# A four-layer attention and state kernel: the group norm's root on another engine, a reordered state stage and a new merge of two streams

**Profiler page.** One profiled execution on the slowest core, in us unless ns is written; L12 is line 12 of the kernel. 1 busy time (PEld: TensorE's weight loads), 2 busy tenths in 40 slices (PEclk: granted clock), 3 DMA queues, 4 the chain that ended last, 5 costly groups with the idle time before them and its releaser, 6 DMA issues.

```text
span 1164.3 us, 18366 instructions
## 1 busy us (share of the span) xinstructions
PE 914.1 (79%) x6608; PEld 660.2 (57%) x6608; DVE 684.2 (59%) x2145; ACT 663.0 (57%) x1409; POOL 132.5 (11%) x114
## 2 busy tenths in 40 slices
PE   3989989899999997465388997979998988934525
PEld 2656666677766564243155665758786755623413
DVE  2678747365545667638465795654635356683653
ACT  1668746578878874021055784666978796711201
POOL 4000110120011000131320000012010100003021
PEclk9799989999999998677578898999999998967856
DMA  8001404250113030031040012232302110304000
GB/s 263 1 1 45 122 1 87 73 150 17 42 53 114 1 92 1 0 91 37 0 145 1 1 46 49 66 93 96 71 7 54 45 33 1 91 0 91 0 1 18
DMA packets 33256, 61.16 MB, mean 53 GB/s; under 512 B 4272, under 2 KB 25264, under 8 KB 30672
## 3 DMA queue, kind: packets, MB, share of 16 engines
q1 hardware_dynamic: 26800, 36.73, 13.3%
q0 software_dynamic: 5936, 21.63, 5.5%
q10 hardware_dynamic: 432, 1.64, 0.4%
HBM read 51.20 MB, written 8.78 MB: 52 GB/s over the span
## 4 chain that ended last, share of the span: by engine, by line
PE 53%; DVE 22%; ACT 11%; issue 5%; POOL 5%; DMA 3%; SPq 0%; POOLq 0%; DVEq 0%
PE psL L643 14%; PE psB L732 9%; PE psL L650 7%; ACT pq L997 5%; PE psL L788 5%; PE psA L719 5%; PE psO L750 5%; ACT pt L1007 4%; POOL gr L603 4%; DVE stk L1404 4%; DVE pq L1253 3%; PE psA L704 3%; PE psL L671 3%; DVE psA L1244 2%; DVE stk L1407 2%
## 5 line engine op out<-in xcount | busy, mean ns | idle before, releaser
L997 ACT ACTIVATE pq<-pq,rmax 128x256 f32<-128x256 f32 (+1 forms) x640 | 326.2, 554 | 50.3 <-DVE rmax L1253 48.3
L1253 DVE CUSTOM_DVE_ANT_0 pq<-psA,pm 128x256 f32<-128x256 f32 (+1 forms) x512 | 230.9, 488 | 157.7 <-PE psA L704 145.7
L732 PE MATMUL psB<-ident,pq 128*128 128x128 f32 x1536 | 249.4, 289 | 19.0 <-ACT pt L1007 18.0
L1007 ACT ACTIVATE pt<-psB 128x512 f32<-128x512 f32 x384 | 229.1, 600 | 56.1 <-PE psB L732 55.0
L732 PEld LDWEIGHTS psB<-ident,pq 128*128 128x128 f32 x1536 | 178.9, 146 | 87.6 <-ACT pt L1007 43.1
L643 PE MATMUL psL<-actT,place 128*128 128x256 f32 x448 | 116.8, 416 | 11.1 <-DMA place<-in_W_w_co 5.5
L750 PE MATMUL psO<-pt,pm 128*32 128x128 f32 (+1 forms) x2048 | 109.0, 344 | 7.0 <-ACT pt L1007 6.9
L643 PEld LDWEIGHTS psL<-actT,place 128*128 128x128 f32 x448 | 90.8, 210 | 31.9 <-issue 10.9
L551 POOL TENSOR_TENSOR rstd<-veps,mhalf 128x2 f32<-128x2 f32 x28 | 21.6, 773 | 738.2 <-DVE veps L1193 590.3
L704 PE MATMUL psA<-stk 96*128 96x256 bf16 (+1 forms) x512 | 98.5, 275 | 2.6 <-DMA stk<-scr_q 2.6
L671 PE MATMUL psL<-ident,tok 128*128 128x128 f32 x160 | 31.0, 325 | 81.3 <-DVE tok L1199 71.7
(11 more groups left out here) (142 smaller groups left out, 1164.7 us busy)
## 6 DMA issues: line engine op xcount, KB each, us to landing
stk<-scr_v SPq DMA_DIRECT2D x8, 1024.0 KB, 9.4
place<-in_W_w POOLq DMA_DIRECT2D x4, 1024.0 KB, 6.5
place<-in_W_m POOLq DMA_DIRECT2D x4, 1024.0 KB, 6.6
scr_q<-stk SPq DMA_DIRECT2D x8, 384.0 KB, 2.8
stk<-scr_q SPq DMA_DIRECT2D x8, 384.0 KB
stk<-scr_q SPq DMA_DIRECT2D x8, 256.0 KB
place<-in_W_w_qkv POOLq DMA_DIRECT2D x2, 768.0 KB, 6.4
scr_kc<-stk SPq DMA_DIRECT2D x4, 384.0 KB, 2.7
```

The costliest lines, as they stand in the source:

```text
L732: mm = pe.matmul(t[:, j * P:j * P + P], p[:, j * P:j * P + P], ident[:, :], is_transpose=True, start=(j == 0), stop=True, skip_group_check ...
L997: ins = act.activation(p[:, j * keys:j * keys + keys], p[:, j * keys:j * keys + keys], ACT.Exp, bias=z.rmax[:, col:col + 1], scale=-1.0)
L1007: act.activation(pt_tile(r, i % 4), psB[n % T_RING][:, :], ACT.Copy).then_inc(p_full.sem, 1)
L1253: ins = dve.tensor_tensor_reduce(pq_tile(q)[:, j * keys:j * keys + keys], s[:, j * keys:j * keys + keys], low, 1.0, -NEG, ALU.add, ALU.min ...
```

**Starting point.**

| what | value |
|---|---|
| median of 3 runs | 1166.03 us (1162.93 to 1169.74) |
| profiled execution, its own time | 1166.13 us |
| its span | 1164.3 us |
| PE busy | 914.1 us (79%) |
| DVE (VectorE) busy | 684.2 us (59%) |
| ACT (ScalarE) busy | 663.0 us (57%) |
| POOL (GpSimd) busy | 132.5 us (11%) |
| mean granted PE clock | 0.886 |
| chain that ended last | PE 53%, DVE 22%, ACT 11%, issue 5%, POOL 5%, DMA 3% |

**Reference program.**

```python
# end of the third layer
x = out + hidden_state
x = (x - mu) * rsqrt(var + 1e-6) * gamma + beta
# the last layer ("state stage")
xa = _ln(x, ln1_w, ln1_b)
sx = concatenate([state[:, 1:2] - xa[:, :1], xa[:, :-1] - xa[:, 1:]])
xxx = tanh((xa + sx * maa_x) @ maa_w1)          # five mixes of width 32
xxx = einsum('blfd,fde->blfe', xxx, maa_w2)
xk, xw, xv, xr, xg = xa + sx * (maa_stack + xxx)
w = exp(-exp(time_decay + tanh(xw @ td_w1) @ td_w2))
r, k, v, g = xr @ Wr.T, xk @ Wk.T, xv @ Wv.T, silu(xg @ Wg.T)
out = scan over time of s = k v + w s           # 32 heads of 8
og = (out - mean) / sqrt(var + 1e-5) * gn_w + gn_b   # the group norm, per head
x1 = x + og * g @ Wo.T                          # then a channel-mix block
```

**Modification.** The group norm's root is a square root on ACT with a reciprocal on VectorE, in place of GpSimd's power. The mixes and projections of the state stage come in the order MIDDLE. The norm at the end of the third layer takes four fused instructions on VectorE in place of two and two row-wide ones. The weight lk stays in SBUF and is no longer loaded into a shared place, and the loads of that place are issued at another step. On ACT, two copies of a shift column stand ahead of the norm beside them. TURNS is another list of the same form.

```diff
+MIDDLE = ("f2", "f1", "r4.v", "r3", "f3", "f0", "r4", "r4.r", "f4", "r4.k", "r4.g")
 SHIFT = ["n4", "N4", "n5", "N5"] \
-    + ["r0", "r1", "f2", "r4.v", "f1", "r3", "r4", "f3", "r4.r", "f0", "r4.k", "f4", "r4.g", "r5"] + ...
+SHIFT = ["n4", "N4", "n5", "N5", "r0", "r1", *MIDDLE, "r5", "r6", ...
 TURNS = (
...
-          (("lq", "lk", "lv", "lo"), ("r", "k", "v", "g")))
+          (("lq", "lv", "lo"), ("r", "k", "v", "g")))
...
 # GpSimd
-                if it == 0 and last("n1"):
+                if it == 0 and z.s == 0:
                     load(1, 0)
...
-                yield "R9"
-                pool.wait_ge(z.gv_ok.sem, z.gv_ok.at(it, 1))
-                pool.tensor_tensor(z.gr[:, :], z.gs[:, :], mhalf[:, :], ALU.pow).then_inc(z.gr_ok.sem, 1)
+                yield "r5"
+                if last("r5") and it + 1 < B // STREAMS:
+                    load(2, 0, (it, "g"))
...
                 if last("r15") and it + 1 < B // STREAMS:
-                    load(2, 0, (it, "g"))
                     load(1, 0, (it, "fr"))
 # TensorE
...
-                for k, (f, n) in enumerate(((2, "v"), (1, None), (3, "r"), (0, "k"), (4, "g"))):
...
+                for step in MIDDLE:
+                    yield step
+                    if step in MIX_OF:
+                        pe.wait_ge(z.xm_ok.sem, z.xm_ok.at(it, MIXED.index(MIX_OF[step]) + 1))
+                    if step[0] == "f":
+                        mixed(int(step[1]))
+                    elif step == "r3":
+                        decay_in()
+                    elif step == "r4":
+                        decay_out()
+                    else:
+                        if step == "r4.v":
+                            weights(it, 2, 1)
+                        feats(it, z, step[3], W[step[3]], 0, z.xm[:, MIX_OF[step]])
 # ScalarE
...
                 act.activation(z.t0, z.t1, ACT.Square).then_inc(z.gq_ok.sem, 1)
+                yield "R9"
+                act.wait_ge(z.gv_ok.sem, z.gv_ok.at(it, 1))
+                act.activation(z.gr[:, :], z.gs[:, :], ACT.Sqrt).then_inc(z.gr_ok.sem, 1)
 # VectorE
...
-                lk(normalise(it, z, 4, z.res[1]))
-                for n, op in (("gamma", ALU.mult), ("beta", ALU.add)):
-                    dst = z.res[0] if n == "beta" else z.tok
-                    lk(dve.tensor_tensor(c2(dst[:, :]), c2(z.tok[:, :]),
-                                         row(n).rearrange("p (o f) -> p o f", o=1).broadcast_to([P, C, H]), op))
+                for c in range(C):
+                    at = slice(c * H, c * H + H)
+                    ins = dve.scalar_tensor_tensor(out=z.tok[:, at], in0=z.res[1][:, at], scalar=z.mv[:, 2 * c:2 * c + 1],
+                                                   in1=row("gamma"), op0=ALU.subtract, op1=ALU.mult)
+                lk(ins)
+                dve.wait_ge(z.ln_rstd.sem, z.ln_rstd.at(it, 5))
+                for c in range(C):
+                    at = slice(c * H, c * H + H)
+                    ins = dve.scalar_tensor_tensor(out=z.res[0][:, at], in0=z.tok[:, at], scalar=z.rstd[:, c:c + 1],
+                                                   in1=row("beta"), op0=ALU.mult, op1=ALU.add)
+                lk(ins)
...
                 dve.wait_ge(z.gr_ok.sem, z.gr_ok.at(it, 1))
+                lk(dve.reciprocal(z.gs[:, :], z.gr[:, :]))
                 for c in range(C):
-                    ins = dve.tensor_tensor(rows(z.t1, c), rows(z.t1, c), spread(z.gr[:, :], c), ALU.mult)
+                    ins = dve.tensor_tensor(rows(z.t1, c), rows(z.t1, c), spread(z.gs[:, :], c), ALU.mult)
```

More of the change, by code:

```diff
@@ L68 @@
           ["n3", "N3", "t3", "h3.0", "h3.1", "h3.2", "h3.3", "o3h"], []]
-SHIFT = ["n4", "N4", "n5", "N5"] \
-    + ["r0", "r1", "f2", "r4.v", "f1", "r3", "r4", "f3", "r4.r", "f0", "r4.k", "f4", "r4.g", "r5"] + ["r6", "R6", "r7", "R7", "r8", "r9", "R9", "r10", "r11", "n6", "N6"] \
-    + ["r12", "r13", "r14", "r15"]
+MIDDLE = ("f2", "f1", "r4.v", "r3", "f3", "f0", "r4", "r4.r", "f4", "r4.k", "r4.g")
+SHIFT = ["n4", "N4", "n5", "N5", "r0", "r1", *MIDDLE, "r5", "r6", "R6", "r7", "R7", "r8", "r9", "R9", "r10", "r11",
+         "n6", "N6", "r12", "r13", "r14", "r15"]
 ATTEND = [once(a) for a in range(4)]
@@ L146, in place_steps @@
         pair = range(it * STREAMS, it * STREAMS + STREAMS)
-        for name in ("n1", "n2", "x2", "n3", "x3", "r15"):
+        for name in ("n2", "x2", "n3", "x3", "r5", "r15"):
             at[it, name] = max(pair, key=lambda b: where[b, name])
@@ L200 @@
 LNS = 7
-MIXED = (2, 1, 3, 0, 4)
+MIXED = [int(n[1]) for n in MIDDLE if n[0] == "f"]
+MIX_OF = {"r4.v": 2, "r3": 1, "r4.r": 3, "r4.k": 0, "r4.g": 4}
 RES = ("ao", "co", "mo", "lo", "no", "go")
@@ L369, in build @@
         rvec = sb("rvec", NRV)
-        mhalf = sb("mhalf", 64)
+        mhalf = sb("mhalf", 2)
         s_mul, s_low = sb("s_mul", 512), sb("s_low", 512)
@@ L550, in power @@
                 pool.wait_ge(z.ln_var.sem, z.ln_var.at(it, l + 1))
-                pool.tensor_tensor(z.rstd[:, :], z.veps[:, :], mhalf[:, 0:2], ALU.pow).then_inc(z.ln_rstd.sem, 1)
+                pool.tensor_tensor(z.rstd[:, :], z.veps[:, :], mhalf[:, :], ALU.pow).then_inc(z.ln_rstd.sem, 1)
             def added(it, z, n):
@@ L814, in batch @@
                 yield "xk2"
-                weights(it, 2, 0)
+                pe.wait_ge(w_keep.sem, len(KEEP) * 16)
                 feats(it, z, "kc", W["lk"], 0, z.ctxT)
@@ L819, in batch @@
                 yield "xk3"
-                pe.wait_ge(w_keep.sem, len(KEEP) * 16)
                 t = lin(it, z, "gk")
@@ L833, in batch @@
                 yield "q2"
+                weights(it, 2, 0)
                 feats(it, z, "lq", W["lq"], 0, z.actT, after="xT")
@@ L869, in mixed, with decay_in, decay_out @@
                     mm.then_inc(lin_full.sem, 1)
-                for k, (f, n) in enumerate(((2, "v"), (1, None), (3, "r"), (0, "k"), (4, "g"))):
[L872 to L882, removed]
+                def decay_in():
                     t = lin(it, z, "t1")
                     feat(t[:, 0:S], W["td1"], 0, z.xm[:, 1]).then_inc(lin_full.sem, 1)
-                    yield "r4"
+                def decay_out():
                     t = lin(it, z, "t2", "t1")
@@ L1089, in batch @@
                 yield "r0"
-                normed(it, z, "ln5", "xl1_w", "xl1_b", z.xa[:, :, 1:S + 1])
                 act.wait_ge(z.st_in.sem, z.st_in.at(it, 2))
                 shifted_in(z, 1)
+                normed(it, z, "ln5", "xl1_w", "xl1_b", z.xa[:, :, 1:S + 1])
                 yield "r1"
@@ L1095, in batch @@
                 act.activation(z.xxx.rearrange("p c t -> p (c t)"), t[:, :], ACT.Tanh).then_inc(lin_act.sem, 1)
[L1096 to L1114, removed]
+                def decay():
+                    t = full(it, z, "t2")
+                    for i in range(2):
+                        ins = act.activation(z.wT[:, i, :], t[:, i * S:i * S + S], ACT.Exp, bias=vec("decay", i))
+                    ins.then_inc(lin_act.sem, 1)
+                    act.wait_ge(lin_act.sem, LIN_OUT[z.b(it), "t2"])
+                    w = z.wT.rearrange("p c t -> p (c t)")
+                    act.activation(w, w, ACT.Exp, scale=-1.0).then_inc(z.w_ok.sem, 1)
@@ new lines, in batch @@
+                for step in MIDDLE:
+                    yield step
+                    if step in ("r4.v", "r4.r", "r4.k"):
+                        dst = {"v": z.vT, "r": z.rT, "k": z.kT}[step[3]]
+                        plain(it, z, step[3], dst.rearrange("p c t -> p (c t)"))
+                    elif step == "r3":
+                        t = full(it, z, "t1")
+                        act.activation(z.td, t[:, 0:S], ACT.Tanh).then_inc(lin_act.sem, 1)
+                    elif step == "r4":
+                        decay()
+                    elif step == "r4.g":
+                        t = full(it, z, "g")
+                        act.activation(z.g2, t[:, :], ACT.Tanh, scale=0.5).then_inc(z.g_th.sem, 1)
@@ L1121, in batch @@
                 yield "r12"
+                shifted_in(z, 0)
                 normed(it, z, "ln6", "xl2_w", "xl2_b", z.xa[:, :, 1:S + 1])
-                shifted_in(z, 0)
                 yield "r13"
```

**Predicted.** The prediction took the kernel to be bound by latency where the change acts, and summed 1166 - 34 (root) + 3 (loading back) - 3 (shorter norm) - 2 (mixes) - 1 (clock) to 1129 us, 8 in 10 between 1112 and 1145.

**After the run.** Faster: a run takes 7.3% less time than it did.

The kernel after takes 1081.45 us (1079.45 to 1083.71, 4 runs); the kernel before took 1167.88 us on the same chip. The ratio is 0.9266 [0.9229, 0.9304], so 86 us are gone, where 37 were forecast. Beside the experiments the kernel before took 1164.6 and 1165.6 us, so differences between kernels of different groups of runs are uncertain by some 3 us. The profiled execution has a span of 1081.8 us and a mean granted PE clock of 0.918 (before: 0.886).

A forecast was written before the change was run, and what follows sets the result against it.

The forecast's parts named there:

- The root: In the four group norms, replacing GpSimd's 10.5 us power by about 2.1 us saves some 8.5 us each, 34 us in all.
- the clock: In the stretches of the powers that vanish, a denser run may win a little through PE's granted clock: 1 us.
- The table loads: On ACT, 1.28 us ahead of each root, and four loads back of 1.28 us, partly hidden: 3 us lost.
- The shorter norm: First norm of the state stage loses two row-wide passes: about 1.2 us saved per batch, 3 us counted in all.
- The list of turns: The new merge of the two streams, unreadable from the rows: 0 on average with the moved loads, plus or minus 12 us.
- The order of mixes: In the state stage, spacing the mixes from their projections spares PE a few waits, 2 us in all.
- The rival: New merge exposes table loads or VectorE waits in many attention tiles, losing over 40 us: about 1175 us; slower given 0.02.

**Why the prediction was right in its direction and wrong in its size.**

**What was forecast.** 1129 us, between 1112 and 1145: 34 us for the group norm's root, less 3 for table loads, small sums for the rest, and nothing on average for the new list of turns. The kernel took 1081.45 us, 31 us below the lower bound.

**The root: right, and a little too small.** The step was that VectorE's wait for GpSimd's 10.5 us power lies on the path in all four group norms, and that about 2.1 us take its place each time. It held, with 1.4 us in place of the 2.1. VectorE's wait went from 42.6 to 3.3 us with 2.2 us of reciprocals added, 37.1 us. With the power put back alone into the kernel after, it took 1118.0 us, 36.6 more. With the root alone moved in the kernel before, it took 1118.1 us, 46.5 less; the surplus lies in a stretch of attention without any root, where the same 2738 matmuls took 375.9 in place of 386.4 us at a mean granted clock of 0.97 in place of 0.94. The forecast counted 1 us for the clock, and looked for it in the stretches of the powers.

**The table loads: too dear.** The forecast charged a table load to each root and another 3 us for loading back. There are indeed 25 loads of 1.28 us where there were 17, but three of the four ahead of the roots were over before the variances were there, so that VectorE waits 3.3 us in all four together. What loading back costs was not measured by itself. The Trainium skill, page "ScalarE: Activation LUTs", section "What ACT_TABLE_LOAD costs", puts a load at about 1283 ns, and the trace has 1283 ns for each. That section of the Trainium skill adds about 1380 ns of drain to every switch to a different set; the trace of the kernel after shows no such gap, as in its tail an ACTIVATE ended at 1070.06 us, a load ran from 1070.08 to 1071.36, and the next ACTIVATE began at 1071.38.

**The shorter norm: its size is not settled.** It was to give 3 us, 1.2 at each of the four places less what is hidden. What VectorE still does behind the norm's root fell from 2.2 to 0.9 us (402.55 to 404.74 us before, 393.95 to 394.83 after). With it, the moved weight loads and the shift columns undone together, the kernel took 1084.6 us, 3 us more, within what the runs vary, so how much of it reaches the end is open.

**The list of turns: the step that failed.** The forecast said that the merge could not be read from the rows, and gave it 0 with plus or minus 12 us. With the old list alone put back into the kernel after, it took 1125.3 us: the list is worth 44 us there. It moves about 135 matmuls, of attention, out of stretches in which PE is busy nine tenths of the time into the state stages, in which PE waited. The two long stretches of the trace in which attention prevails became 30 us shorter, and the four of the state stages 10 us shorter too. Part of it comes with a higher clock: over the whole span PE is busy 15 us less with the same matmuls, at 0.918 in place of 0.901.

**The order of mixes: mis-sized by more than ten times.** The forecast said that spacing mixes and projections would spare PE 2 us. With the old order alone put back, the kernel took 1110.5 us, 29 more, and PE's wait for finished mixes rose from 1.8 to 26.7 us.

**The main cause of what was measured** is therefore twofold: the short root, and the new list of turns together with the new order of mixes. The root gives 37 us by its own wait (46.5 us, with the clock, in the kernel before). The other 37 to 50 us (1118.1 - 1081.5 with the root counted first, 86.4 - 36.6 with the root counted last, each uncertain by some 3 us and with the small edits in it) come from the list and the order of mixes together, and neither has them alone: the new list in the kernel before brought 9 us (1155.6), and the new order under the old list none (1125.3 with all edits but the list, 1118.1 with the root alone). Filling the state stages with attention pays only if these do not stand still between mix and projection: put into the old state stage, the new list shortened the attention stretches by 30 us all the same, and the state stages became 24 us longer, PE and VectorE standing still between mixes and projections (PE 26.3 us, before 9.9; VectorE 40.8, before 28.5). The new order in turn needs the new list: under the new list it took 27 us out of the state stages, under the old one, with the small edits, 5, although the mixes' waits fell there too (VectorE's from 27.4 to 15.4 us). Those 5 us were lost again in the attention stretches, which became 10 us longer. There PE was busy 12 us more with 18 matmuls more, and in the second of them the granted clock was 0.95 in place of 0.97 (383.6 in place of 375.9 us). Why the clock was lower there isn't settled.

**The other side.** The rival was that the new list exposes waits in the attention tiles, for 1175 us. The list did have such a side, but in the state stages and with the old order of mixes only, where it ate 24 of its 30 us.

**What to carry to other kernels.**

When a diff swaps a merge of two instruction streams, its share cannot be set to nothing because the rows don't name it: cut the trace by stage, see how busy the limiting engine is in each, and ask how much work could be moved from the full stages into those with room. A change of order within a stage and a new interleaving have to be judged, and tried, together; here either alone gave 9 us or less, and both 37 to 50. And an instruction on which a strictly ordered engine waits can cost its full length for both streams, as these powers did (42.6 us of waiting for four of 10.5 us), so that a slow one is worth moving first, even if it has only 64 elements per partition.

**What the runs showed of the hardware that was not expected.**

**The same stretch of attention took 8 to 10.5 us more or less with the granted clock.** Three kernels with the old list were compared from the output of batch 1 on. In three windows of 20 us the kernel before had a granted clock of 0.83 each time (1.00 is 2.4 GHz, 0.50 is 1.2 GHz), the one with the root alone moved 1.00, 0.85 and 0.98, and the one with all edits but the list 0.83, 0.82 and 0.84. The whole stretch took 386.4, 375.9 and 383.6 us. Ahead of it PE had been busy 5.4, 11.1 and 10.4 us in the 20 us that end 20 us before the output, and 16.3, 16.0 and 15.8 us in the last 20 us. The idle time of the power alone does not explain this, since the third kernel has none; what decided over the clock isn't settled.

**GpSimd's power is dear by the element.** 128x2 took 0.77 us and 128x64 took 10.55 us, which is (10.55 - 0.77) / 62, or 0.158 us for each further element of a partition. ACT's square root of the same 128x64 took 0.26 us. VectorE's reciprocal took 0.25 us for 16 elements, read from PSUM, and 0.55 us for 64, read from SBUF, or about 6 ns for each further element; the forecast had taken the former for the latter.

**A waiting engine holds up both streams.** The Trainium skill, page "PSUM — Partial Sum Buffer", section "Engine vs sequencer instructions", calls the queues of ScalarE, VectorE and GpSimd strictly first in, first out. The trace agrees: beside each of GpSimd's powers VectorE was busy for less than 0.1 of 10.6 us, although the other stream had work: after the second power PE began that stream's attention tiles at 578.50 us, 1.05 us after the norm's own transposes, and had waited for nothing there but its own queue.
